# Weighting the gathered rows on DVE and copying transposed activations on ACT

**Profile.** The page is one execution under the profiler, slowest core; times in us unless marked ns, Lnnn a source line. Parts: engine busy times, 40 slices in busy tenths (PEclk is TensorE's granted clock), DMA queues, the critical chain, the costliest instruction groups (busy, mean ns, idle before and its releaser), DMA issues.

```text
span 6703.4 us, 135996 instructions
## 1 busy us (share of the span) xinstructions
PE 4853.9 (72%) x44522; PEld 3797.2 (57%) x44522; DVE 4538.7 (68%) x14790; ACT 4032.3 (60%) x9688; POOL 4097.4 (61%) x4100
## 2 busy tenths in 40 slices
PE   8888787887777787788878787788778877711111
PEld 7865666476645676376655676377655766311111
DVE  5555777687767767688767867688776777744441
ACT  5555566766666666766667666766657666733322
POOL 0000576676666776576766776577766766577775
PEclk9898788888887788878888888878788877955555
DMA  1000122122212222122212222122212222112211
GB/s 41 23 15 19 51 64 60 51 63 60 59 53 63 62 63 60 51 61 60 64 51 56 69 62 60 44 68 62 62 52 53 70 61 59 40 53 52 52 52 42
DMA packets 182079, 362.72 MB, mean 54 GB/s; under 512 B 88000, under 2 KB 90048, under 8 KB 181184
## 3 DMA queue, kind: packets, MB, share of 16 engines
q0 software_dynamic: 131072, 268.70, 15.3%
q1 hardware_dynamic: 50256, 84.79, 4.1%
HBM read 351.10 MB, written 2.10 MB: 53 GB/s over the span
## 4 chain that ended last, share of the span: by engine, by line
PE 32%; DVE 27%; issue 14%; POOL 14%; ACT 9%; SPq 1%; DMA 1%; DVEq 1%; ACTq 0%; POOLq 0%
POOL ffn L1094 14%; PE psum L437 4%; PE psum L447 3%; DVE ffn L1251 3%; PE psum L312 3%; PE psum L407 3%; DVE dk L716 2%; PE psum L283 2%; ACT ffn L1204 2%; PE psum L296 2%; DVE pl L662 2%; PE psum L275 2%; DVE ffn L1249 2%; PE psum L284 2%; PE psum L425 2%
## 5 line engine op out<-in xcount | busy, mean ns | idle before, releaser
L1094 POOL DMA_INDIRECT ffn<-in_kv,ffn x4096 | 4097.2, 1000 | 2569.9 <-issue 1941.3
L1204 ACT ACTIVATE ffn<-ffn 128x128 f32<-128x128 f32 x4096 | 1299.6, 393 | 689.1 <-DMA ffn<-in_kv,ffn 686.4
L623 DVE TENSOR_REDUCE ssq<-sq 128x16 f32<-128x512 f32 x640 | 437.1, 683 | 439.2 <-ACT yz L497 411.9
L494 ACT ACTIVATE sq<-psum 128x512 f32<-128x512 f32 x640 | 379.9, 594 | 480.7 <-PE psum L284 270.1
L283 PEld LDWEIGHTS psum<-wconv,h 128*128 128x128 f32 x4096 | 551.5, 207 | 153.2 <-issue 88.7
L283 PE MATMUL psum<-wconv,h 128*128 128x128 f32 x4096 | 606.4, 295 | 29.3 <-ACT yz L497 28.1
L296 PEld LDWEIGHTS psum<-cst,yz 128*128 128x128 f32 x2560 | 311.7, 151 | 518.0 <-DVE yz L654 252.6
L1348 DVE TENSOR_TENSOR ffn<-ffn 128x1024 f32<-128x1024 f32 x256 | 313.0, 1223 | 420.6 <-ACT ffn L1204 406.5
L296 PE MATMUL psum<-cst,yz 128*128 128x128 f32 x2560 | 438.7, 298 | 214.3 <-DVE yz L654 154.4
L425 PE MATMUL psum<-xg,wm 32*64 32x32 f32 x18432 | 485.5, 273 | 135.4 <-DVE dk L716 62.8
L312 PE MATMUL psum<-cst,pl 128*128 128x96 f32 x4096 | 560.5, 284 | 14.3 <-DVE pl L662 14.3
(11 more groups left out here) (145 smaller groups left out, 8905.8 us busy)
## 6 DMA issues: line engine op xcount, KB each, us to landing
wm<-in_modes SPq DMA_DIRECT2D x192, 384.0 KB
ffn<-in_kv,ffn POOLq DMA_INDIRECT x4096
tower<-pl SPq DMA_DIRECT2D x512, 2.0 KB
h<-in_x SPq DMA_DIRECT2D x64, 48.0 KB
ffn<-in_consts SPq DMA_DIRECT2D x1, 1497.0 KB, 7.8
ffn<-tower SPq DMA_DIRECT2D x32, 32.0 KB
out<-ffn SPq DMA_DIRECT2D x32, 32.0 KB
cst<-in_consts SPq DMA_DIRECT2D x1, 818.0 KB, 4.4
```

Source lines behind the costliest of these rows:

```text
L623: V.tensor_reduce(ssq[:, b * 64 + (i % 4) * 16:b * 64 + (i % 4 + 1) * 16], sq[:, (i % 2) * BANK:(i % 2 + 1) * BANK].rearrange("p (a c) -> ...
L1094: self.nc.gpsimd.indirect_dma_start(out=self.gb[:, at:at + 128], out_offset=None, in_=self.d["kv"], in_offset=bass.IndirectOffsetOnAxis(ap ...
L1204: last = A(row, row, ACT.Identity, scale=self.wt[:, n * TOPK + k:n * TOPK + k + 1])
```

**Timings so far.**

| quantity | before |
|---|---|
| time, median of 3 | 6725.14 us (6715.39 to 6726.67) |
| profiled execution, its own time | 6705.22 us |
| span of its profile | 6703.4 us |
| granted TensorE clock, mean | 0.782 |
| PE busy | 4853.9 us (72%) |
| DVE busy | 4538.7 us (68%) |
| ACT busy | 4032.3 us (60%) |
| POOL busy | 4097.4 us (61%) |

**Computes.**

```python
# per token and head: 16 of 4096 table rows by product keys
kv_scores, indices = _pk(x, Wq_pk, pk_keys)          # softmax weights, row numbers
k = jnp.einsum('bnhk,bnhkd->bnhd', kv_scores, keys_table[ind])
v = jnp.einsum('bnhk,bnhkd->bnhd', kv_scores, values_table[ind])
...
x_ft = jnp.fft.rfft2(x)                              # in each of the 4 layers
```

**Change tried.** The multiplication of the gathered rows by their weights moves from ACT to DVE. On ACT it was 16 instructions of 128x128 a unit, in four events, each with a scalar weight a partition; on DVE it is two instructions of 128x1024 a unit, in two events, with the weights broadcast. The copy of the transposed activations from PSUM to `pl` (`t2_step`) moves from DVE to ACT, at the same slot.

```diff
 # ACT, tower stage
+            def t2_step(i):
+                act.wait_ge(s_bF, bb + i + 1)
+                if i >= 2:
+                    act.wait_ge(s_aF, ab + a_wdft(i - 2) + 1)
+                elif kind == "first" and (not isinstance(g, int) or g > 0):
+                    act.wait_ge(s_out[i], g * (PAIRS // 2 * 128))
+                A(pl[:, (i % 2) * BANK:(i % 2 + 1) * BANK], b_bank[i % 2], ACT.Identity).then_inc(s_bD, 1)
...
                     h_step(i - LAG_T1)
+                if 0 <= i - LAG_T2 < STEPS:
+                    t2_step(i - LAG_T2)
                 if 0 <= i - LAG_W < STEPS:
                     w_step(i - LAG_W)
 # DVE, tower stage
-                V.tensor_copy(pl[:, (i % 2) * BANK:(i % 2 + 1) * BANK], b_bank[i % 2]).then_inc(s_bD, 1)
...
-                if 0 <= i - LAG_T2 < STEPS:
-                    t2_step(i - LAG_T2)
 # timetable
-        for p in range(PARTS):
-            events.append((0.97 + (u + (p + 1) / PARTS) / HEADS, "scale%d%d" % (u, p)))
+        for p in range(2):
+            events.append((0.97 + (u + (p + 1) / 2) / HEADS, "scale%d%d" % (u, p)))
 # ACT event
-        elif kind[0:5] == "scale":
-            u, p = int(kind[5]), int(kind[6])
-            n = j * HEADS + u
-            if p == 0:
-                act.wait_ge(self.s_wt, t + 1)
-                self.settled(act)
-            act.wait_ge(self.s_gath[u % GB][p], t * (HEADS // GB * 64) + 64 * (u // GB + 1))
-            for k in range(p * TOPK // PARTS, (p + 1) * TOPK // PARTS):
-                row = self.gb[:, (u % GB) * 2048 + k * 128:(u % GB) * 2048 + (k + 1) * 128]
-                last = A(row, row, ACT.Identity, scale=self.wt[:, n * TOPK + k:n * TOPK + k + 1])
-            last.then_inc(self.s_u, 1)
 # DVE event
+        elif kind[0:5] == "scale":
+            u, p = int(kind[5]), int(kind[6])
+            rows = self.gb[:, (u % GB) * 2048:(u % GB + 1) * 2048].rearrange("p (k x) -> p k x", k=TOPK)
+            half = slice(p * TOPK // 2, (p + 1) * TOPK // 2)
+            weights = self.wt[:, j * 128 + u * TOPK:j * 128 + (u + 1) * TOPK][:, half]
+            if u == 0 and p == 0:
+                dve.wait_ge(self.s_wt, t + 1)
+            for k in range(2 * p, 2 * p + 2):
+                dve.wait_ge(self.s_gath[u % GB][k], t * (HEADS // GB * 64) + 64 * (u // GB + 1))
+            V.tensor_tensor(rows[:, half], rows[:, half], weights.unsqueeze(2).broadcast_to([P, TOPK // 2, P]),
+                            ALU.mult).then_inc(self.s_u, 1)
         elif kind[0:4] == "fold":
-            dve.wait_ge(self.s_u, t * (HEADS * PARTS) + PARTS * (u + 1))
+            dve.wait_ge(self.s_u, t * (HEADS * 2) + 2 * (u + 1))
```

**Forecast.** Steady groups of about 766 us, paced by DVE in some stretches and by PE and its exchanges with ACT in others, then a gather-bound end. 6725 - 20 (seven groups) - 14 (last stage) = 6691, rounded to 6690 us; range 6570 to 6840.

**Effect.** Change in run time: +0.75%.

| quantity | after |
|---|---|
| time, median of 4 | 6772.64 us (6765.0 to 6783.61) |
| ratio to before | 1.0075, 95% interval 1.006 to 1.0089 |
| profiled execution, its own time | 6776.77 us |
| span of its profile | 6774.9 us |
| granted TensorE clock, mean | 0.774 |

The kernel became slower by 49 us, against a median of before of 6723.95 us in the same comparison.

The account below looks back on a forecast made before the run.

Parts of the forecast that it names:

- Instruction prices: Per instruction: 512 DVE products of 128x1024 at 1223 ns each, 626 us; 512 ACT copies at about 594 ns, 304 us.
- The weights of 0.40 for a microsecond on DVE and 0.15 for one on ACT: Steady groups: chain points over busy share, 27 against 68% and 9 against 60%; products cost 31 us a group, copies 6.
- The copies 2.8% of 766 us: One steady tower group: copies hold 2.8% of the chain, multiplications 2.4%, together 40 us of 766 us.
- In the gather-bound end nothing changes: The gather-bound end of the run, after the steady tower groups: no change in time.
- The last stage ... should give a little more: Last tower stage of a group: ACT, the busier engine, loses some 20 us; gain about 2 us a group, 14 in all.
- The rival: DVE waits for gathers' landings; 1.2 us pieces fall into mode stretches and full steps: 15 us a group, 6830 us; slower 0.37.

**Why the prediction was wrong.**

The prediction was 6690 us with a range of 6570 to 6840 and favoured a faster kernel; 6772.64 us were measured, 0.75% slower, inside the range but on the other side.

**The cause.** The slowdown comes from the products on DVE. With only them moved the kernel took 6919.74 us, 198 us more than before; with only the copies moved it took 6663.26 us, 58 us less. On top of the moved copies the products cost 109 us (6772.64 less 6663.26), and that outweighs the 58. DVE's load is enough for such a price: 512 reductions of the same length (620.6 us in all), bound to nothing and placed on DVE where the products stand, cost 183 us on top of the moved copies. They ran with the multiplications still on ACT, so how the 109 us divide between load, waits for landings and longer gathers stays open. Waiting is not the main part: with the products placed later, DVE waited 119 us less for gathers and the kernel was 43 us slower. The granted clock moved too: from the kernel with the copies alone to this one its mean fell from 0.784 to 0.774 and PE's busy time rose by 60 us. Whether that is a result of PE waiting more is not shown; in the mode stretches, where 65 us of the loss against the kernel before lie, PE's busy time rose by only 5.

**Instruction prices: right.** The products were put at 1223 ns and the copies at 594; the trace shows 1223 and 598.

**The weights of 0.40 for a microsecond on DVE and 0.15 for one on ACT: the step that failed.** By them, less what ACT was rid of and a gain in the last stage, the products were to cost some 77 us over seven groups. Moved alone they cost 198, on top of the copies 109 (of which 16 lie in the tail). The weights were averages over the run of before, taken as constants. By the whole of the time and DVE's busy time the products cost 0.19 us for each us added when DVE stood at 4220 us (109 for 584), 0.34 when it stood at 4539 us (198 for 577), and 0.42 on top of 4803 us when the products were cut into 16 instructions of one row each (96 for 227). A sum of terms priced one by one cannot show that.

**"The copies 2.8% of 766 us": failed as well.** Copies were credited with 21 us of chain a group, less 6 us on ACT, about 108 us over seven groups. Alone they gave 58, with the products already on DVE 147. In the traces of the copies alone, the stretches that hold them gained 70 us over seven groups, and the last stages, which hold none, lost 23 at a lower granted clock (0.893 in place of 0.926) with the same work on DVE and ACT. A share of the chain is what an instruction holds now, not what its going gives: with them moved alone POOL's share rose from 14 to 19% while DVE's fell from 27 to 20%.

**"In the gather-bound end nothing changes": wrong.** It grew by 18 us in the trace, and 16 us of the time came back when ACT did the multiplications in the tail alone. The mean gather there is 965 ns before, 993 after, 968 with that run. DVE had idle time there; but its products, and above all the folds and other two-input instructions that they moved, held up the gathers.

**"The last stage ... should give a little more": wrong.** It was credited with 14 us and grew by 7 us over six groups. In a piece of it ACT fell from 87.7 of 118 us to 67.9 of 115 us and DVE rose from 71.5 to 80.4. Being the busier engine had not made ACT the limit, as far as this pair of kernels shows. Against the kernel with the copies alone the stages did get 16 us shorter, but their granted clock differs too (0.893 there, 0.911 here), so ACT's relief has no price of its own.

**The rival: half right.** It named products in DVE's order waiting for landings, and products in mode stretches and full steps. The mode stretches did carry it: +65 us over seven groups, on average 3.1 and 3.5 us in the first two of a group, where DVE takes some 6.5 us more and has nothing to give away. The full steps did not, since 16 copies left each; in the stages after the first they became 39 us shorter. The waiting was not the main cost.

The sum, from forecast to measured, depends on the order. With the copies first: 50 us from the copies, 18 from the products, 14 from the last stage, together 82 against 83 (6691 less 6725 is -34, measured +49). Each half by itself: 50 from the copies, 121 from the products and the last stage, and some 91 back because the two moves together cost less than one by one (58 less and 198 more would be +140); together 80 in rounded numbers. That the measured time lay inside the range says nothing for the working.

**What to carry to other kernels.**

Before work moves onto the engine with the larger chain share, look for stretches where it takes and gives nothing back: here the mode stretches carry the loss, while the totals (719 us less work on the two engines together by the forecast) told the opposite. Split a swap into its halves and time both: one half was worth 58 us by itself, and the kernel with the copies alone is the fastest of all that were run. Price the second move at the load that the first leaves, not at that of the kernel before.

**What the runs showed of the hardware.**

An indirect DMA issue on POOL was held up when it began while DVE was in a long instruction with two SBUF tile inputs. Counted from the trace of the kernel after, all 4096 gathers by the DVE instruction that had begun last and still ran when the gather began (columns: gathers, mean ns of one):

```
DVE idle                                               1149    944
TENSOR_TENSOR, two inputs in SBUF, 512 to 1600 columns 1004   1295
TENSOR_TENSOR, two inputs in SBUF, up to 256 columns    299    954
TENSOR_TENSOR, one input in PSUM                         44    944
TENSOR_REDUCE                                           305    945
SCALAR_TENSOR_TENSOR, up to 128 columns                 266    944
TENSOR_SCALAR                                           183    943
MAX8, FIND_INDEX8, MATCH_VALUE_LOAD, MATCH_REPLACE8     437    944
COPY of PSUM, L723                                       53   1308
COPY of PSUM, all others                                299    944
all others                                               57    943
```

Of the gathers that overlap the new product and no other TENSOR_TENSOR, the 291 that began before it did, or with it, have means of 943 to 965 ns by quarters of a microsecond, and the 87 that began up to 0.75 us after it 1416 to 1673 ns. So the order of starting mostly decides. It does not always: while 636 gathers were under way, with no TENSOR_TENSOR running when they began, one with two SBUF inputs and 512 columns or more began, and 11 of these gathers took over 1 us, up to 3.84. Ten of the 11 had begun during the PSUM copy at L723, which is the 1308 ns in its row; why there is open. With the same products placed later in the timetable the tail's mean gather was 968 ns; none over 1 us began behind a first fold there, where 13 had. Of the gathers beside the 512 idle reductions, the 548 that overlapped one of them and no TENSOR_TENSOR had a mean of 943 ns, and none took more than 961.

The Trainium skill, "SBUF — State Buffer", section "Who interferes with whom", says that a DVE instruction with two SBUF inputs contends with a GpSimd instruction that reads SBUF, that at most one SBUF input outside the two-port modes does not, that on trn2 a reduction never does, and that issue order decides who blocks. This case's traces agree in the main: a mean of 1295 ns against 944 behind the long TENSOR_TENSOR with two SBUF inputs, 944 with one input in PSUM, 945 behind reductions; the 11 gathers above are against the last point. The same section reports a probe in which `tensor_tensor` did not stall a DMA; here it did stall the gathers, and the measurement decides.

A product by rows, with one tile input and a scalar a partition, kept DVE busy for 211 ns for 128x128 (865.7 us for 4096), against 153 ns a row in the large product (626.1 us for the same 4096 rows). The 568 gathers that began during one had a mean of 987 ns.
